# Score and second-pass products of the eight-wide attentions: from 128 contracted rows to the 64 that hold the head's strip

## The chip, the cores and the metric

One Trainium2 chip, eight cores, one program on all of them. Two cores share one of the four sequences: each computes most of the network for its whole sequence and the last attentions and experts for its own 256 tokens. The metric is the device time of the slowest core in microseconds, the median over runs.

## What is computed

A decoder of four layers on x of 4 x 512 x 128. Each layer adds a self-attention, a cross-attention to 77 context rows and a feed-forward part to the residual stream, each on a layer norm of it. In outline:

```python
x = x + L0_attn(_layernorm(x))     # 16 heads of 8, causal, with a slope per head on the distance
x = x + L0_xattn(_layernorm(x), ctx_1024)            # 16 heads of 8, squared relu in place of softmax
x = x + L0_ffn(_layernorm(x))
x = x + L1_attn(_layernorm(x))     # 16 heads of 8, full
x = x + L1_xattn(...)              # heads of 64
x = x + L1_ffn(_layernorm(x))
x = x + L2_attn(_layernorm(x))     # 16 heads of 8: first causal ("g"), then a window of 32 ("l")
...                                # L2_xattn, L2_ffn, L3_attn: heads of 64, Fourier, heads of 64
x = x + L3_xattn(ctx_1024, ctx_1024, _layernorm(x), mask)   # 16 heads of 8
x = x + L3_ffn(_layernorm(x))
```

A softmax attention with heads of eight is, for each of the 16 heads, as in L3_xattn:

```python
logits = jnp.einsum('bhqd,bhkd->bhqk', qh, kh) / jnp.sqrt(DEPTH)      # DEPTH = 8
logits = logits + mask * -1000000000.0
attn = jax.nn.softmax(logits, axis=-1)
out = jnp.einsum('bhqk,bhkd->bhqd', attn, vh)
```

Everything is float32.

## The kernel before

Thirteen sub-layers run one after the other, each as one block in which TensorE, VectorE, ScalarE, GpSimd and the DMA queue have their own list of steps and wait for each other's semaphores. The five softmax attentions with heads of eight are L0_attn, L1_attn, L2_attn_g, L2_attn_l and L3_xattn. `Attention` builds all of them (`wide` is false there; it is true for heads of 64, and `relu` is true for L0_xattn).

**Operands.** A head's query has 32 rows, its *strip*: three roundings of the eight features, the row of the maximum, slopes and mask features. Four heads share 128 rows. The keys stand so in `k_parts` (128 rows, four heads, per 512 keys). The queries stand in `q_heads`: each head has its own 512 columns over all 128 rows, its strip in place `pos % 4` and zeros in the other 96 rows. So a product over 128 rows gives that head's scores alone.

**Steps.** A head is scored twice. The *score* step (L1544, for the context L1535) has queries as weights and keys streaming; VectorE takes the row maxima out of it into `guard_thin` (L1762). For a pair of heads the *guard* step (L1563) transposes those maxima, and VectorE and ScalarE copy them into the maximum's row of `q_heads` (L1770, L1812). The *expo* step, the second pass (L1600), has the keys as weights and the queries streaming; ScalarE takes the exponential out of it (L1848) into the tiles that the trace calls `p` and `v`. In the causal ones GpSimd clears the later keys (L1001). The *value* step (L1639) multiplies by values: four heads at a time on 32 columns each. Scores and expos each have two PSUM banks and wait for the reader of the last but one.

Masks are added by products of their own: an identity of bf16 over 128 rows as weights or streaming against the mask. In the causal attentions one such product of 128 columns follows every score (L1547). In L2_attn_l one stands ahead of the scores of two query tiles (L1539) and one ahead of the second pass of two key tiles (L1588). L1_attn and L3_xattn have none. Between the steps late operands are made by products of 32, 1 and 2 rows (L1133 to L1142), and at the start of a block `keep_warm` (L553) issues products of bf16 whose results nobody reads.

**Order.** `plan_quads` writes one list of steps and all engines follow it: two expos, a few scores ahead, a guard when a pair is scored, value steps two pairs behind. TensorE runs it in order. `rows(pos)` gives the 32 rows of a head's strip.

Of the kernel before, what the change touches and what calls it, by code (L numbers as in the profile page):

```python
# [47 lines left out]
class Pack:  # L48
# [11 lines left out]
    def array(self):  # L60
        out = np.zeros((128, self.width), self.parts[0].dtype)
        for (col, wide, rows), a in zip(self.at.values(), self.parts):
            out[:rows, col:col + wide] = a
        return out


def strips(w, order, extra=None):

    rows = w.shape[0]
    out = np.zeros((rows, len(order), STRIP), w.dtype)  # L70
    for n in range(COPIES):
        out[:, :, 1 + 8 * n:9 + 8 * n] = w.reshape(rows, -1, 8)[:, order, :]
    for feature, v in (extra or {}).items():
        out[:, :, feature] = v[:, order]
    return out.reshape(rows, -1)
# [603 lines left out]
class Attention:  # L679
# [41 lines left out]
    def rows(self, pos):  # L721

        return slice(STRIP * (pos % 4), STRIP * (pos % 4) + STRIP)

    def q_col(self, pos):
        return pos % RING * N if self.wide else pos * self.nq
# [771 lines left out]
    def attend_tensor(self, e):  # L1498

        co, s = self.sub.core, self.sub.s  # L1500
        ps = co.ps
        for step in self.steps:
# [11 lines left out]
            elif kind == "score":  # L1514
                _, pos, t, _ = step
                if not self.wide and pos % 4 == 0 and t == self.score_steps[0] and pos:

                    self.operand_wait(e, pos // 4)
                r, q, k = slice(0, 128), co.q_heads if not self.wide else co.q_high, \
                    co.k_parts if not self.wide else co.k_both  # L1520
                if self.wide:

# [4 lines left out]
                qc = self.q_col(pos)  # L1527
                bank = ps[:, SCORE_BANK + n % 2, :]
# [3 lines left out]
                if t == ("ctx",):  # L1532
                    kc = self.k_col(pos, "ctx")
                    for i in range(self.tiles):
                        last = e.matmul(bank[:, i * 80:i * 80 + 80], q[r, qc + i * 128:qc + i * 128 + 128],  # L1535
                                        k[r, kc:kc + 80], start=True, stop=True, skip_group_check=True)
# [4 lines left out]
                for i, qt in enumerate(t if t != ("ctx",) else ()):  # L1541
                    first, m, mc, mask = self.score_keys(qt)
                    kc, at = self.k_col(pos, 0) + first, self.score_cols(i, m).start
                    last = e.matmul(bank[:, at:at + m], q[r, qc + qt * 128:qc + qt * 128 + 128], k[r, kc:kc + m],  # L1544
                                    start=self.pattern != "local", stop=mask is None, skip_group_check=True)
                    if mask is not None:
                        last = e.matmul(bank[:, at + mc:at + mc + mask.shape[1]], co.identity_b[:, :], mask,  # L1547
                                        start=False, stop=True, skip_group_check=True)
                last.then_inc(s["score"], 1)
            elif kind == "guard":  # L1550
                u = step[1]

                e.wait_ge(s["maximum"], self.upto[("score", u)])
                if self.own and self.ctx:

                    e.wait_ge(s["guard_ready"], u + 1)
                if n >= 1:

                    e.wait_ge(s["guarded"], n * self.guards)
                g = self.guard()  # L1560
                m = g.shape[3]
                for i in range(self.tiles):
                    last = e.transpose(ps[0:m, TURN_BANK, i * 128:i * 128 + 128], g[:, u % 2, i, :],  # L1563
                                       co.c("identity"))
                last.then_inc(s["guard_turned"], 1)
            elif kind == "expo":
                _, pos, tiles, _ = step
                u = self.unit_of[pos]
                if n >= 2:

                    e.wait_ge(s["relu" if self.relu else "probs"], n - 1)
                if self.relu and n == 0:

                    e.wait_ge(s["keep_ready"], 1)
                if self.relu and pos % 4 == 0 and pos and tiles == self.step_tiles[0]:
                    self.operand_wait(e, pos // 4)
                if not self.relu:

                    e.wait_ge(s["guarded"], (u + 1) * self.guards)
                if self.wide and n == 0:  # L1580
                    e.wait_ge(s["taken_v"], self.taken(4, "v"))
                    e.wait_ge(s["taken_s"], self.taken(4, "s"))
                if self.ones and n == 0:

                    e.wait_ge(s["filled"], 3)
                if self.pattern == "local":
                    end = self.places(tiles)[-1].stop
                    e.matmul(ps[:, EXPO_BANK + n % 2, 0:end], co.identity_b[:, :], co.masks_b["local_t"][:, 0:end],  # L1588
                             start=True, stop=False, skip_group_check=True)
                for t, place in zip(tiles, self.places(tiles)):  # L1590
                    first, m, mask = self.expo_queries(t)
                    bank = ps[:, EXPO_BANK + n % 2, place]
                    kc, qc = self.k_col(pos, t), self.q_col(pos) + first
                    if self.wide:
                        e.matmul(bank, co.k_both[:, kc:kc + 128], co.q_high[:, qc:qc + m], start=True, stop=False,  # L1595
                                 skip_group_check=True)
                        last = e.matmul(bank, co.k_high[0:65, kc:kc + 128], co.q_low[0:65, qc:qc + m], start=False,  # L1597
                                        stop=mask is None, skip_group_check=True)
                    else:
                        last = e.matmul(bank, co.k_parts[:, kc:kc + 128], co.q_heads[:, qc:qc + m],  # L1600
                                        start=self.pattern != "local", stop=mask is None, skip_group_check=True)
                    if mask is not None:
                        last = e.matmul(bank[:, 0:mask.shape[1]], co.identity_b[:, :], mask, start=False,
                                        stop=True, skip_group_check=True)
                last.then_inc(s["expo"], 1)
            elif kind == "value":
                if not self.wide:
                    self.value_quad(e, step)
                    continue
                _, pos, tiles, _ = step  # L1610
                g = pos // self.per_group

                if n == 0:
                    e.wait_ge(s["taken_s"], self.taken(len(self.jobs + self.late), "s"))
                e.wait_ge(s["probs"], n + 1)
                opens, closes = tiles == self.step_tiles[0], tiles == self.step_tiles[-1]
                if opens and g >= 2:

                    e.wait_ge(s["lifted"], 2 * g - 2)
                for t, place in zip(tiles, self.places(tiles)):  # L1620
                    first, m, _ = self.expo_queries(t)
                    keys = self.ctx_rows if t == "ctx" else 128
                    last = e.matmul(ps[:, VALUE_BANK + g % 2, first:first + m], co.v[0:keys, self.v_cols(pos, t)],  # L1623
                                    self.probs(n)[0:keys, place], start=opens and t == tiles[0],
                                    stop=closes and t == tiles[-1], skip_group_check=True)
                last.then_inc(s["valued"], 1)
# [1024 lines left out]
```

## Time and profile before

| | |
|---|---|
| median of 3 runs | 1026.38 us (1018.08 to 1071.15) |
| profiled execution, its time | 1023.74 us |
| its span on the slowest core, core 7 | 1022.0 us |
| spans of the cores | 1001.8 to 1022.0 us |
| TensorE busy | 897.5 us (88%), 4300 products, 4300 weight loads |
| VectorE, ScalarE, GpSimd busy | 605.7 (59%), 514.5 (50%), 76.9 us (8%) |
| second pass, heads of eight (L1600) | 288 products, 114.5 us, 431 ns each |
| score, heads of eight (L1544) | 256 products, 100.3 us, 417 ns each |

The time of a run is that of the slowest core, the profile is that core's. TensorE's products are pipelined: one is counted from its issue to its end while the next already streams, so the sum of its times is more than its work. A weight load (PEld) overlaps the product before it where it can. The granted clock is TensorE's: 1.00 is 2.4 GHz and 0.50 is 1.2 GHz; a number between is a mean over a stretch, or a throttled stretch of one die. The slice row of the page shows it at 0.7 to 1.0 in most slices.

### The profile page before, as it was taken

What the parts mean: (1) busy time and instruction counts of PE and PEld (TensorE: products, weight loads), DVE (VectorE), ACT (ScalarE), POOL (GpSimd) and SP (SyncE); (2) the same over time, 40 slices, a digit from 0 to 9 for tenths busy, and PEclk for the clock granted to TensorE, in tenths of its full rate; (3) what the DMA queues carried; (4) which work ended last, traced back from release to release, by engine and by line L of the source; (5) the groups of instructions that cost most, each with busy time, mean ns of one, the idle gap of its engine ahead of it and who ended that gap; (6) DMA issues with size and microseconds to landing.
All of it is one profiled execution on the core that took longest, in us unless ns stands there. A gap on an engine that the chain in (4) does not pass through costs nothing. (4 is left out here: it accounts for less than half of the span.)

```text
span 1022.0 us, 12715 instructions; the slowest of 8 cores (1001.8 to 1022.0 us)
## 1 busy us (share of the span) xinstructions
PE 897.5 (88%) x4300; PEld 536.1 (52%) x4300; DVE 605.7 (59%) x1386; ACT 514.5 (50%) x1043; POOL 76.9 (8%) x181
## 2 busy tenths in 40 slices
PE   1999888889989889989978998888799988899988
PEld 0554535544434445546633554376355555776667
DVE  2673463667727676776437763675767545784434
ACT  1365453345656766654322554344665516774432
POOL 2223000000003000000030232000200000001000
PEclk9998797968999999999987887789999989999579
DMA  4000200200000000000020000000000030003100
GB/s 136 1 1 1 87 11 22 79 6 0 2 1 23 1 0 1 1 1 1 1 65 1 1 1 19 38 1 9 0 1 1 1 119 0 2 1 116 60 1 6
DMA packets 3485, 20.81 MB, mean 20 GB/s; under 512 B 657, under 2 KB 1246, under 8 KB 2654
## 3 DMA queue, kind: packets, MB, share of 16 engines
q1 hardware_dynamic: 3422, 20.00, 6.0%
q8 instruction: 36, 0.59, 0.2%
q14 instruction: 27, 0.22, 0.1%
HBM read 19.87 MB, written 0.13 MB: 20 GB/s over the span
## 5 line engine op out<-in xcount | busy, mean ns | idle before, releaser
L1848 ACT ACTIVATE p<-ps 128x512 f32<-128x512 f32 (+5 forms) x212 | 111.5, 533 | 108.4 <-PE ps L1597 81.0
L1762 DVE TENSOR_REDUCE guard_thin<-ps 128x1 f32<-128x512 f32 (+4 forms) x256 | 119.0, 494 | 53.5 <-PE ps L1547 27.8
L1623 PE MATMUL ps<-p,v 128*128 128x512 f32 (+5 forms) x368 | 147.4, 499 | 0.0
L553 PE MATMUL ps<-idle,identity_b 128*128 128x512 bf16 x336 | 112.5, 456 | 12.1 <-PEq L1931 8.1
L1600 PE MATMUL ps<-q_heads,k_parts 128*128 128x512 f32 (+4 forms) x288 | 114.5, 431 | 5.4 <-ACT v L1848 2.6
L1848 ACT ACTIVATE v<-ps 128x512 f32<-128x512 f32 (+4 forms) x180 | 81.2, 475 | 55.3 <-PE ps L1600 52.8
L1595 PE MATMUL ps<-q_high,k_both 128*128 128x512 f32 (+4 forms) x184 | 108.0, 588 | 0.9 <-DVE q_low L1776 0.8
L1544 PE MATMUL ps<-k_parts,q_heads 128*128 128x512 f32 (+4 forms) x256 | 100.3, 417 | 4.7 <-DVE guard_thin L1762 4.2
L1762 DVE TENSOR_REDUCE guard_wide<-ps 128x1 f32<-128x512 f32 (+1 forms) x128 | 82.0, 655 | 15.6 <-PE ps L1544 8.7
L1600 PEld LDWEIGHTS ps<-q_heads,k_parts 128*128 128x128 f32 x288 | 58.6, 215 | 55.5 <-ACT v L1848 31.0
L1791 DVE RECIPROCAL sums<-sums 128x128 f32<-128x128 f32 x64 | 60.6, 948 | 20.1 <-ACT sums L1828 19.5
L1623 PEld LDWEIGHTS ps<-p,v 128*128 128x128 f32 (+1 forms) x368 | 65.2, 192 | 13.2 <-ACT p L1848 3.4
L1544 PE MATMUL ps<-k_both,q_high 128*128 128x512 f32 (+1 forms) x128 | 65.0, 514 | 7.5 <-DVE guard_wide L1762 3.1
L1544 PEld LDWEIGHTS ps<-k_parts,q_heads 128*128 128x128 f32 x256 | 52.7, 213 | 29.1 <-DVE guard_thin L1762 20.1
L553 PEld LDWEIGHTS ps<-idle,identity_b 128*128 128x128 bf16 x336 | 36.2, 113 | 60.3 <-issue 48.9
L1597 PE MATMUL ps<-q_low,k_high 65*128 65x512 f32 (+4 forms) x184 | 65.3, 356 | 0.0
L1639 PE MATMUL ps<-v 128*32 128x512 f32 (+4 forms) x432 | 58.3, 518 | 2.2 <-DVE v L1783 1.6
L1595 PEld LDWEIGHTS ps<-q_high,k_both 128*128 128x128 f32 x184 | 35.6, 193 | 25.4 <-issue 19.5
L1407 DVE TENSOR_TENSOR k_both<-ps,k_both 64x512 fp32r<-64x512 f32 (+1 forms) x56 | 32.2, 574 | 27.3 <-ACT k_both L1369 26.2
L1597 PEld LDWEIGHTS ps<-q_low,k_high 65*128 65x128 f32 x184 | 35.4, 192 | 22.5 <-issue 22.5
L1327 PE MATMUL ps<-xt,weights_odd 128*128 128x512 f32 x64 | 34.3, 623 | 7.4 <-DVE q_low L1407 6.2
L1196 DVE CAST q_heads<-ps 32x512 fp32r<-32x512 f32 (+1 forms) x48 | 30.5, 636 | 15.2 <-PE ps L1142 14.8
(346 smaller groups left out, 1493.1 us busy)
## 6 DMA issues: line engine op xcount, KB each, us to landing
gate_up<-in_L_ffn_gate_up SPq DMA_DIRECT2D x1, 2816.0 KB, 16.0
weights_odd<-in_L_ffn SPq DMA_DIRECT2D x1, 2135.0 KB, 9.6
weights_odd<-in_L_attn SPq DMA_DIRECT2D x1, 2113.0 KB, 8.9
weights_odd<-in_L_xattn SPq DMA_DIRECT2D x1, 2050.0 KB, 8.1
weights_odd<-in_L_ffn SPq DMA_DIRECT2D x1, 1540.0 KB, 8.2
weights_odd<-in_L_xattn SPq DMA_DIRECT2D x1, 1359.0 KB, 7.7
weights_even<-in_L_xattn SPq DMA_DIRECT2D x1, 832.5 KB, 5.7
weights_odd<-in_L_attn_g SPq DMA_DIRECT2D x1, 816.5 KB, 5.2
```

The source lines that it names most:

```text
L553: e.matmul(self.ps[:, bank, :], self.identity_b[:, :], self.idle[:, :], start=True, stop=True, skip_group_check=True)
L1327: last = e.matmul(bank[:, 0:src.shape[1]], w("wq" if kind == "q" else "wk")[:, at], src, start=True, stop=True, skip_group_check=True)
L1407: e.tensor_tensor(low, self.pair_source(kind, pair)[rows, 0:n], high, ALU.subtract).then_inc(s["low"], 1)
L1544: last = e.matmul(bank[:, at:at + m], q[r, qc + qt * 128:qc + qt * 128 + 128], k[r, kc:kc + m], start=self.pattern != "local", stop=mask i ...
L1595: e.matmul(bank, co.k_both[:, kc:kc + 128], co.q_high[:, qc:qc + m], start=True, stop=False, skip_group_check=True)
L1597: last = e.matmul(bank, co.k_high[0:65, kc:kc + 128], co.q_low[0:65, qc:qc + m], start=False, stop=mask is None, skip_group_check=True)
L1600: last = e.matmul(bank, co.k_parts[:, kc:kc + 128], co.q_heads[:, qc:qc + m], start=self.pattern != "local", stop=mask is None, skip_group ...
L1623: last = e.matmul(ps[:, VALUE_BANK + g % 2, first:first + m], co.v[0:keys, self.v_cols(pos, t)], self.probs(n)[0:keys, place], start=opens ...
L1639: last = e.matmul(co.ps[STRIP * i:STRIP * i + STRIP, VALUE_BANK + q // 2, first:first + m], co.v[:, self.v_cols(4 * q + i, t)], self.probs ...
L1762: last = e.tensor_reduce(g[:, qt:qt + 1], bank[:, self.score_cols(i, m)], AX.X, ALU.max, negate=True)
L1791: link(e.reciprocal(sums, sums))
L1848: e.activation(self.probs(n)[0:keys, 0:m], bank, ACT.Exp, scale=self.scale).then_inc(s["probs"], 1)
```

## The change

`half_rows(pos)` gives the 64 rows in which the head's strip lies: 0 to 63 for the first two heads of four, 64 to 127 for the other two. For heads of 64 and for L0_xattn it gives all 128. Score products over own keys and over the context, and the products of the second pass, take both operands from these rows. The rows left out hold zeros in `q_heads`. The order of instructions on every engine, their waits, the tiles and the number of columns are the same: 2213 rows of the program on TensorE's list before and after.

```diff
+    def half_rows(self, pos):
+
+        if self.wide or self.relu:
+            return slice(0, 128)
+        return slice(64 * (pos % 4 // 2), 64 * (pos % 4 // 2) + 64)
...
-                r, q, k = slice(0, 128), co.q_heads if not self.wide else co.q_high, \
+                r, q, k = self.half_rows(pos), co.q_heads if not self.wide else co.q_high, \
                     co.k_parts if not self.wide else co.k_both
...
-                        last = e.matmul(bank, co.k_parts[:, kc:kc + 128], co.q_heads[:, qc:qc + m],
+                        r = self.half_rows(pos)
+                        last = e.matmul(bank, co.k_parts[r, kc:kc + 128], co.q_heads[r, qc:qc + m],
                                         start=self.pattern != "local", stop=mask is None, skip_group_check=True)
```

The score products use `r` as before: `q[r, ...]` and `k[r, ...]` in L1535 and L1544.

## Rows read from the trace of the kernel before

**Rows 1.** Busy time by stretch, core 7: length, engines busy (instructions), clock, DMA share, GB/s.

```profile
34.00:102.00 68.00, 63.22 (x371) 34.84 (x374) 39.45 (x78) 37.06 (x83) 18.01 (x62) 0.93 0.00 1
214.00:297.00 83.00, 77.45 (x321) 35.26 (x320) 53.09 (x86) 47.33 (x84) 0.00 (x0) 0.89 0.00 1
557.00:627.00 70.00, 65.98 (x364) 37.01 (x366) 39.64 (x78) 35.11 (x79) 18.06 (x63) 0.77 0.00 1
662.00:706.00 44.00, 39.19 (x367) 32.32 (x365) 26.47 (x78) 21.48 (x48) 0.00 (x0) 0.90 0.00 1
945.00:970.00 25.00, 22.98 (x110) 16.37 (x112) 10.91 (x31) 11.09 (x31) 0.00 (x0) 0.57 0.15 62
```

**Rows 2.** Waits, 44 to 94 us: waiter, releaser, us in total, times, longest.

```profile
DVE guard_thin L1762 <- PE ps L1547: 10.8, 22, 1.0
...
PEld ps L1600 <- ACT v L1848: 4.4, 6, 0.8
```

**Rows 3.** L2_attn_g: second-pass products on core 1 and 7; TensorE and clock on core 1.

```profile
L1600 PE MATMUL ps<-q_heads,k_parts x64: 274/386/580, 556.7 to 609.6; 128*128 128x512 f32 x16, 128*128 128x384 f32 x16, 128*128 128x256 f32 x16, 128*128 128x128 f32 x16
...
L1600 PE MATMUL ps<-q_heads,k_parts x64: 334/464/689, 567.4 to 626.3; 128*128 128x512 f32 x16, 128*128 128x384 f32 x16, 128*128 128x256 f32 x16, 128*128 128x128 f32 x16
...
546.00:610.00 64.00, 58.84 (x365) 0.98 0.01 1
```

**Rows 4.** Weight loads in order of time, L1_attn: start, us, operands, [idle before <-releaser].

```profile
251.95 0.42 PEld L1563 LDWEIGHTS ps<-consts,guard_thin 128*128 128x128 f32 x4 [0.35 <-DVE guard_thin L1762]
...
253.99 0.19 PEld L1600 LDWEIGHTS ps<-q_heads,k_parts 128*128 128x128 f32 x1 [0.84 <-ACT p L1848]
254.10 0.19 PEld L1544 LDWEIGHTS ps<-k_parts,q_heads 128*128 128x128 f32 x1
254.34 0.19 PEld L1600 LDWEIGHTS ps<-q_heads,k_parts 128*128 128x128 f32 x1
...
259.96 0.18 PEld L1142 LDWEIGHTS ps<-spreading 2*128 2x128 f32 x1
260.51 0.19 PEld L1544 LDWEIGHTS ps<-k_parts,q_heads 128*128 128x128 f32 x1 [0.37 <-issue]
```

**Rows 5.** Products in order of time, at three places (rows*columns of the weights, then streamed).

```profile
28.58 0.48 PE L1162 MATMUL ps<-weights_odd,consts 1*128 1x128 f32 x2
...
29.41 0.48 PE L1162 MATMUL ps<-weights_odd,consts 1*128 1x128 f32 x2
...
31.32 0.47 PE L1133 MATMUL ps<-q_high,spreading 32*128 32x512 f32 x1
...
95.77 1.94 PE L1639 MATMUL ps<-v 128*32 128x512 f32 x8
...
260.19 0.40 PE L1142 MATMUL ps<-spreading 2*128 2x512 f32 x1
```

**Rows 6.** Weight loads of a score and of the mask behind it, L0_attn.

```profile
60.37 0.19 PEld L1544 LDWEIGHTS ps<-k_parts,q_heads 128*128 128x128 f32 x1
60.66 0.10 PEld L1547 LDWEIGHTS ps<-causal_b,identity_b 128*128 128x128 bf16 x1
```

**Rows 7.** TensorE alone by stretch, core 7: length, busy (products), clock, DMA.

```profile
29.00:33.40 4.40, 4.40 (x22) 1.00 0.00 0
33.50:36.90 3.40, 3.37 (x12) 0.50 0.00 0
...
95.00:106.00 11.00, 10.30 (x49) 0.50 0.01 1
```

**Rows 8.** L0_xattn on core 1 and core 2: second-pass products; TensorE and clock.

```profile
L1600 PE MATMUL ps<-q_heads,k_parts x16: 495/503/578, 116.2 to 132.5; 128*128 128x512 f32 x16
...
L1600 PE MATMUL ps<-q_heads,k_parts x16: 495/686/987, 123.0 to 144.0; 128*128 128x512 f32 x16
...
116.00:133.00 17.00, 15.28 (x65) 1.00 0.01 2
...
123.00:144.50 21.50, 21.17 (x65) 0.68 0.00 1
```

## The prediction

> **What bounds the kernel now.** The sub-layers run one after the other, so a change inside five of them is priced there. I first read the busy time of the engines from each one's first score to its last second-pass product [rows 1]: 68, 83, 70, 44 and 25 us, together 290 of the 1022 us. The reader is to see that no engine is full. TensorE's 9 in 10 counts each product to its end while the next one already streams, VectorE and ScalarE stand at 5 to 6 in 10. Then I read who waits for whom in 50 us of L0_attn [rows 2]: TensorE's weight loads of the second pass stand 4.4 us for ScalarE's exp, while VectorE's maximum stands 10.8 us for the causal mask behind the score. It is a ring of three engines, two banks deep on each side, and TensorE works through it in program order, so a delay on TensorE is partly hidden in its own waits and partly passed on.
>
> How much is passed on, two cores show. In L2_attn_g core 1 needed 52.9 us from its first to its last second-pass product (556.7 to 609.6) at a granted clock of 0.98; core 7 needed 58.9 us (567.4 to 626.3) at 0.77 [rows 1, 3]. A clock slower by 1.27 made the same work longer by 1.11. If all of TensorE's time followed its clock, 0.11 / 0.27 = 0.4 of a delay on TensorE would come out at the end; if only two thirds do (the streaming and the loads, not the fixed ways to PSUM and back), it is 0.6. I take 0.6; the bounds are 0.4 and 1.
>
> **The change, part by part.** 560 products (256 scores over own keys, 32 over the context, 272 of the second pass) get operands of 64 rows in place of 128. Order, waits, columns and everything on the other engines stay. So three things can change: the time of a product and of its weights, what stands between two products of different height, and the clock.
>
> *The product itself: nothing.* It streams the same 128 to 512 columns. Weights of 2 rows load in 0.18 us where those of 128 rows take 0.19 [rows 4], so 64 rows gain nothing either.
>
> *Between two products.* Where the form stays, TensorE loads the next weights beside the running product: the loads of a 128-row score and of the second pass behind it come at 254.10 and 254.34, 0.24 us for 512 columns [rows 4]. Where the form changes this stops. The product of 2 rows that starts at 260.19 [rows 5] is followed by a load of 128 rows only at 260.51, after 0.37 us of waiting for nothing that the profile shows [rows 4]. A load is done 0.11 us later (253.99 to 254.10 in the same rows, the time until the next load may start), so the next product streams from 260.62, 0.43 us after the last one in place of 0.24: 0.2 us for the switch. A second place says the same: two products of 1 row start at 28.58 and the next two at 29.41, with two of 128 rows and of the same 128 columns between [rows 5]; four products and two switches take 0.83 us, where the loads of four transposes of that size are through in 0.42 [rows 4]. Again 0.2 us a switch. These rows show 1 and 2 rows against 128; 64 against 128 occurs nowhere, so the price lies between 0 and 0.20 us, and I take the upper end, as both places pay it in full. The Trainium skill, TensorEngine Tiling (Array Packing), Key Properties, says that changing the tiling mode, not just the tile, drains TensorE, and lists 2x row tiling as a mode; by that rule each switch is paid. At the lower end, with no switch paid, the sum below loses its first term, 39 us.
>
> In the order of TensorE's products the form (rows by columns, in steps of 32, 64, 128) changes 58 times in L0_attn, 58 in L1_attn, 44 in L2_attn_g, 26 in L2_attn_l and 28 in L3_xattn before; with the change 176, 96, 162, 146 and 51 times. That is 118 + 38 + 118 + 120 + 23 = 417 more. The reason is seen in [rows 6]: score, causal mask, second pass. Score and second pass become 64 rows, the mask stays an identity product of 128 rows, so each score is left and re-entered over a switch. 184 of the 417 lead into such a mask (64 + 64 + 56). Its bf16 weights load in 0.10 us against 0.19 [rows 6], and even now it is not loaded ahead beside a long score, so there I take half, 0.10 us (bounds 0 and 0.20). 184 x 0.10 + 233 x 0.20 = 18 + 47 = 65 us on TensorE, and 0.6 of it is **39 us**: 10 each in L0_attn and L2_attn_g, 11 in L2_attn_l, 5 in L1_attn, 3 in L3_xattn. With 0.4 it is 26 us, with all of it 65. Behind a held product stand, in TensorE's queue, the next score, the value products and the guard's transposes, and behind these VectorE's maximum and ScalarE's exp.
>
> *The clock.* A busy TensorE is not enough for 2.4 GHz (granted 1.00): from 95 to 106 us it is busy 10.3 of 11 us and has 0.50, which is 1.2 GHz, while core 1 has 0.98 in L2_attn_g with TensorE busy 58.8 of 64 [rows 3, 7]. What it did before the falls differs in form: up to 33.4 us, with the clock about to fall at 33.5, it was busy without a pause (4.4 of 4.4 us), on products of 1 row between those of 128, then of 32 rows [rows 5, 7]; the stretch from 95 to 106 us opens with values of 32 columns [rows 5], as most of it goes on. So long runs that fill a part of the array ran into the lower level. Scores and second pass, half of the work in these stages, now fill half of it. How far that goes can't be told from rows of full or nearly empty products; I take it that three stages lose the clock for two thirds of their work. L2_attn_l, whose masks stay full, I leave as it is, and L3_xattn is at 0.57 already [rows 1].
>
> The price comes from L0_xattn, which the change leaves alone. Core 1 needs 16.3 us (116.2 to 132.5) at 1.00, core 2 needs 21.0 us (123.0 to 144.0) at 0.68 [rows 8]. 0.68 means (1 - 0.68) / 0.5 x 21 = 13.4 us at the lower level, which cost 4.7 us: 0.35 of each us, so work at 1.2 GHz takes 1 / 0.65 = 1.54 times its time. L0_attn: 68 + 10 us, two thirds, x 0.54 = 28. L1_attn: 83 us of which (1 - 0.89) / 0.5 x 83 = 18 are at the lower level now, so 65 + 5, two thirds, x 0.54 = 25. L2_attn_g: on core 7 70 us at 0.77; on core 1's time and clock (64 us [rows 3]) it would be (64 + 10) x 1.54 = 114 all at 1.2 GHz against 70 + 10 = 80; two thirds of the difference are 23. Together **76 us**. None of it is one bound, all three stages and L2_attn_l wholly at the lower level (42 + 38 + 34 + 25 = 139) the other.
>
> **The sum.** The profiled execution took 1023.7 us, of which 1022.0 is the span; the median of the three runs is 1026.4. 1023.7 + 39 + 76 = 1139 us.
>
> **Rivals.** *The clock holds, the switches cost.* 1023.7 + 39 = 1063 us, from 1050 (0.4 passed on) to 1089 (all). For it: score and second pass still fill half of the array, and the products ahead of the falls in [rows 5, 7] were thinner than that. Against it: L1_attn has the clock at 0.89 now with full products [rows 1], so there is little to spare.
>
> *Halves run side by side* (the other side: not slower). Neighbouring heads in the plan often lie in different halves: 96 times (22 + 39 + 25 + 10) a product of one half directly follows one of the other. If TensorE streams these together, as products on different 32 columns run beside each other (eight of 512 columns in 1.94 us at 1.2 GHz [rows 5]; one after the other they would stream for 3.4), and nothing drains, 96 x 0.24 x 0.6 = 14 us go: 1010 us. It takes both, and is decided by the switch: from 0.055 us a switch on, 417 of them eat the 23 us of TensorE's time that it brings. The Trainium skill, TensorEngine Tiling (Array Packing), Key Properties, has it that different tiles can load weights and multiply in parallel; no run here shows two row tiles at once.
>
> *Nothing happens.* The switch between 64 and 128 rows is free, the halves don't meet, the clock stays: 1024 us. Against it stand all switches of [rows 4, 5].
>
> **How the numbers follow.** The forecast (switches and a lost clock) has 0.62, switches alone 0.23, nothing 0.09, halves side by side 0.06. The range 1050 to 1190 takes in the first rival whole and the forecast up to 127 of the clock's 139 us; left out are the two others and 0.04 above. Over 2% slower, about what a measurement of this kernel can tell from no change, is over 1047: the forecast and nearly all of the first rival, 0.83. Within 2% are the other two rivals and the low end of the first, 0.13. Over 2% faster would need more than the 14 us: 0.04.
>
> **What would show it.** Right: loads of the mask and of the products behind it that wait for nothing shown, some 0.1 and 0.2 us each, in L0_attn, L2_attn_g and L2_attn_l; a granted clock near 0.5 in much of L0_attn, L1_attn and L2_attn_g; the other sub-layers unchanged. Wrong: loads of a 128-row mask that start as early after a 64-row score as now, two half products that start within less than 0.1 us of each other, or a granted clock in those stages as before. If the clock stays, the time is near 1063; if L2_attn_l falls too, near 1164.

## The result, and the profile after

The changed kernel takes 1188.97 us (median of 4 runs, 1176.86 to 1190.67) against 1031.35 before (now 4 runs, 1018.08 to 1071.15): 1.160 times as long, 95% interval 1.150 to 1.169. Medians take in all runs; the ratios and their intervals, here and below, leave out runs that a lower clock of a whole die made longer. The profiled execution took 1188.66 us, with a span of 1186.9 us on core 6. Lines have moved: the score is L1550 now, its causal mask L1553, the second pass L1607, the masks of L2_attn_l L1545 and L1594, the guard L1569.

From the page of the changed kernel: busy time of the engines, the granted clock in the 40 slices, and two of the costliest groups (busy us, mean ns of one | idle before, and what ended it).

```profile
PE 1074.3 (91%) x4300; PEld 597.7 (50%) x4300; DVE 610.5 (51%) x1386; ACT 518.0 (44%) x1043; POOL 77.4 (7%) x181
...
PEclk9555597955658999999985556755688887899569
...
L1607 PE MATMUL ps<-q_heads,k_parts 64*128 64x512 f32 (+5 forms) x288 | 153.9, 582 | 6.5 <-ACT v L1855 2.5
...
L1607 PEld LDWEIGHTS ps<-q_heads,k_parts 64*128 64x128 f32 (+1 forms) x288 | 75.4, 285 | 103.8 <-issue 55.8
```

The number of instructions and the work of VectorE and ScalarE are those of before. A second-pass product is counted with 582 ns in place of 431. Its weight loads stand 103.8 us, 55.8 of them for nothing that the profile shows, where before they stood 55.5 us, most of it for ScalarE. The slices have long rows of 5.

Where the time lies is read from each stage, from its first score to its last second-pass product, on core 1, as cores 6 and 7 stood at 0.81 over some 160 us of both profiles, at different places. Before and after (length, TensorE busy and products, clock, DMA, GB/s): L0_attn, L1_attn, L2_attn_g, L2_attn_l, L3_xattn.

```profile
32.30:97.10 64.80, 59.78 (x367) 0.99 0.00 1
...
206.60:286.80 80.20, 74.11 (x322) 0.95 0.00 1
546.90:609.60 62.70, 57.54 (x358) 0.98 0.01 1
643.20:684.20 41.00, 35.70 (x335) 0.98 0.01 1
925.20:948.70 23.50, 22.01 (x104) 0.57 0.02 7
```

```profile
34.50:137.80 103.30, 101.67 (x367) 0.55 0.00 1
...
248.80:363.10 114.30, 109.21 (x320) 0.54 0.00 1
622.10:725.60 103.50, 101.87 (x358) 0.50 0.00 1
760.70:847.30 86.60, 85.95 (x335) 0.50 0.00 0
1090.00:1116.40 26.40, 25.54 (x103) 0.50 0.00 1
```

The five grew by 38.5, 34.1, 40.8, 45.6 and 2.9 us, together 161.9 of the 167.7 us by which this core's span grew (1001.8 to 1169.5). On this core they now run almost wholly at 1.2 GHz, L2_attn_l too, and that stage grew most. (On all cores the granted clock is 0.50 in L2_attn_l and 0.50 to 0.55 in L0_attn and L2_attn_g; L1_attn varies from 0.51 to 0.70.) TensorE is "busy" 85.95 of 86.6 us in L2_attn_l: a busy share alone doesn't tell the clock.

What answers to [rows 2], waits of L0_attn on core 6, 40 to 130 us (us, times, longest); one more wait of the stretch of [rows 2] in the kernel before; and weight loads of L2_attn_l on core 6 after the change.

```profile
DVE guard_thin L1769 <- PE ps L1553: 39.1, 46, 2.7
...
PEld ps L1553 <- issue: 16.9, 48, 0.5
...
PEld ps L1607 <- ACT v L1855: 4.1, 4, 1.2
```

```profile
PEld ps L1547 <- issue: 3.5, 19, 0.3
```

```profile
790.05 0.10 PEld L1594 LDWEIGHTS ps<-local_t_b,identity_b 128*128 128x128 bf16 x1
790.43 0.50 PEld L1607 LDWEIGHTS ps<-q_heads,k_parts 64*128 64x128 f32 x2 [0.28 <-issue]
791.07 0.10 PEld L1545 LDWEIGHTS ps<-local_b,identity_b 128*128 128x128 bf16 x1
```

TensorE's loads and products wait 10 us in these 90 for the other engines, where before it was 15 in 50; VectorE's maximum waits 39.1 us for TensorE, before 10.8. The loads of the mask stand for nothing that the profile shows ("issue") 48 times, 0.35 us each. They did so before, 19 times in 50 us and 0.18 us each, so the forecast's sign for the change of form is there as a growth by 0.17 us, at the lower clock, where the forecast had some 0.1. In L2_attn_l the weights of 64 rows come 0.38 us after the mask's, when its 320 columns have streamed (0.27 us at 1.2 GHz), and a step from mask to mask takes 1.02 us.

### The profile page after: what moved, and what is told of

The parts are those of the page before. It is cut to its first block and busy times, and to the rows that moved or that the text cites. A ratio compares the mean times of both kernels' runs of the same rounds, so it can differ in the third digit from the quotient of the medians.

```text
span 1186.9 us, 12715 instructions; the slowest of 8 cores (1152.1 to 1186.9 us)
## 1 busy us (share of the span) xinstructions
PE 1074.3 (91%) x4300; PEld 597.7 (50%) x4300; DVE 610.5 (51%) x1386; ACT 518.0 (44%) x1043; POOL 77.4 (7%) x181
## 5 line engine op out<-in xcount | busy, mean ns | idle before, releaser
L1769 DVE TENSOR_REDUCE guard_thin<-ps 128x1 f32<-128x512 f32 (+4 forms) x256 | 123.2, 496 | 165.4 <-PE ps L1553 88.0
L1607 PE MATMUL ps<-q_heads,k_parts 64*128 64x512 f32 (+5 forms) x288 | 153.9, 582 | 6.5 <-ACT v L1855 2.5
L1630 PE MATMUL ps<-p,v 128*128 128x512 f32 (+5 forms) x368 | 156.0, 524 | 0.0
L1550 PE MATMUL ps<-k_parts,q_heads 64*128 64x512 f32 (+4 forms) x256 | 136.7, 566 | 0.6 <-DVE guard_thin L1769 0.6
L1607 PEld LDWEIGHTS ps<-q_heads,k_parts 64*128 64x128 f32 (+1 forms) x288 | 75.4, 285 | 103.8 <-issue 55.8
L1601 PE MATMUL ps<-q_high,k_both 128*128 128x512 f32 (+4 forms) x184 | 112.5, 612 | 0.9 <-DVE q_low L1783 0.8
L1550 PEld LDWEIGHTS ps<-k_parts,q_heads 64*128 64x128 f32 x256 | 71.3, 296 | 43.9 <-issue 35.5
L1769 DVE TENSOR_REDUCE guard_wide<-ps 128x1 f32<-128x512 f32 (+1 forms) x128 | 82.2, 656 | 19.5 <-PE ps L1550 10.8
L1646 PE MATMUL ps<-v 128*32 128x512 f32 (+4 forms) x432 | 84.5, 717 | 2.2 <-DVE v L1790 1.6
L1630 PEld LDWEIGHTS ps<-p,v 128*128 128x128 f32 (+1 forms) x368 | 68.0, 200 | 13.9 <-ACT p L1855 3.8
L1550 PE MATMUL ps<-k_both,q_high 128*128 128x512 f32 (+1 forms) x128 | 67.7, 535 | 6.7 <-DVE k_both L1413 2.6
L1603 PEld LDWEIGHTS ps<-q_low,k_high 65*128 65x128 f32 x184 | 36.8, 200 | 24.5 <-issue 24.5
L1270 ACT ACTIVATE q_heads<-ps 32x512 fp32r<-32x512 f32 (+1 forms) x36 | 19.9, 554 | 61.4 <-PE ps L1148 61.2
```

The costliest lines, as they stand in the source:

```text
L1607: last = e.matmul(bank, co.k_parts[r, kc:kc + 128], co.q_heads[r, qc:qc + m], start=self.pattern != "local", stop=mask is None, skip_group ...
L1646: last = e.matmul(co.ps[STRIP * i:STRIP * i + STRIP, VALUE_BANK + q // 2, first:first + m], co.v[:, self.v_cols(4 * q + i, t)], self.probs ...
L1769: last = e.tensor_reduce(g[:, qt:qt + 1], bank[:, self.score_cols(i, m)], AX.X, ALU.max, negate=True)
```

## The experiments

Two causes are to be told apart, for L2_attn_l above all: products that fill half of the array (A), and the changes of form at which TensorE stands still, the *drains* of the texts below (C). The rows below are in the form of the windows above.

**One stage alone, and all but it.** `half_rows` gives 128 rows for every stage but one, and the other way round.

```diff
-        if self.wide or self.relu:
+        if self.wide or self.relu or self.pattern != "local":     # e1; == "local" in e2
```

> 64 rows in L2_attn_l alone, all other stages with 128. Theory A (products of half the rows cost the clock in whatever stage they make up most of): L2_attn_l is entered with the full clock, loses it by itself and takes 85 to 87 us in place of 41 to 43, at a granted clock near 0.5; the total rises by 43 to 46 us to about 1076. Rival B (the forecast's step: its masks of 128 rows keep the clock, the fall in the changed kernel is carried over from L2_attn_g): clock above 0.9, L2_attn_l 50 to 54 us, total about 1042.

1075.78 us against 1023.71, ratio 1.045 (1.035 to 1.055). L2_attn_l on core 2 and on core 4:

```profile
656.90:735.30 78.40, 77.20 (x335) 0.59 0.00 0
```

```profile
651.10:737.70 86.60, 85.95 (x335) 0.50 0.00 1
```

Five cores have 78.4 us at 0.59, less than A's 85 to 87, three have 84.1 to 86.6; the total is A's. The stage loses the clock by itself, and B falls. Which of the two, A or C, takes it this run doesn't tell, as it has both. Core 2 still has the full clock from 664 to 670 us, so there the price of a change can be read without it: that stretch and weight loads in it, then weight loads on core 1 of the kernel before, at 0.98.

```profile
664.00:670.00 6.00, 5.68 (x29) 1.00 0.00 0
```

```profile
664.92 0.10 PEld L1545 LDWEIGHTS ps<-local_b,identity_b 128*128 128x128 bf16 x1
665.16 0.29 PEld L1550 LDWEIGHTS ps<-k_parts,q_heads 64*128 64x128 f32 x2
665.54 0.10 PEld L1594 LDWEIGHTS ps<-local_t_b,identity_b 128*128 128x128 bf16 x1
```

```profile
662.19 0.10 PEld L1539 LDWEIGHTS ps<-local_b,identity_b 128*128 128x128 bf16 x1
...
662.53 0.10 PEld L1588 LDWEIGHTS ps<-local_t_b,identity_b 128*128 128x128 bf16 x1
```

From mask to mask it is 0.62 us in place of 0.34. Two changes cost 0.28 us, 0.14 each, on TensorE. The Trainium skill, TensorEngine Tiling (Array Packing), Key Properties, says that a change of the tiling mode drains TensorE; the trace agrees, with this price. At 1.2 GHz a step takes 1.02 us (above), of which its 640 columns (320 of the mask, twice 160) stream 0.53; so a change there costs about 0.24 us, as an estimate from these two numbers.

> 64 rows in all stages of the change except L2_attn_l, which has 128 again. Theory A: L2_attn_l is back at 41 to 48 us, the first microseconds at the lower clock that L2_attn_g leaves behind; total 1189 - 43 = about 1146. Rival B (the low clock is carried over): L2_attn_l stays at 55 us or more, total 1155 or more.

1139.85 us, ratio 1.116 (1.111 to 1.121). L2_attn_l on core 1:

```profile
763.90:806.20 42.30, 36.99 (x336) 0.95 0.00 1
```

On all cores it is 41.8 to 42.3 us at 0.95 or 0.96, though L2_attn_g ran at 0.50 just before. So the 45 us of L2_attn_l stand by themselves. The rest of the change gives 1139.85, where the forecast without its 11 us for this stage is 1128.

**Half filled, without and with changes of form.** Only the first two heads of every four take fewer rows.

```diff
-        if self.wide or self.relu:
+        if self.wide or self.relu or pos % 4 // 2:
             return slice(0, 128)
-        return slice(64 * (pos % 4 // 2), 64 * (pos % 4 // 2) + 64)
+        return slice(0, 65)                                       # e3; slice(0, 64) in e4
```

> The first two heads of every four contract over rows 0 to 64 (65 rows, one more than half, which the array takes in the form of 128), the other two over 128: 280 of the 560 products are half filled, and the form never changes more often than in the kernel before. Theory A (rows in use set the clock): L0_attn, L1_attn, L2_attn_g and L2_attn_l lose part of the clock, total 1060 to 1110. Rival C (the time goes to the drains at a change of form, and the clock falls because TensorE stands still there): no drain, no loss, total 1026 to 1040.

> The same with 64 rows for the first two heads of every four: 280 products of 64 rows and 339 more changes of form than before (417 in the changed kernel). Theory A: the granted clock falls as with 65 rows, and the changes of form add up to 339 x 0.16 x 0.6 = 33 us to its time. Rival C: 339 of 417 drains cost 339 / 417 of the 158 us, total about 1160, while 65 rows cost nothing.

With 65 rows 1040.53 us, ratio 1.018 (1.010 to 1.026); with 64 rows 1121.71 us, ratio 1.100 (1.092 to 1.108). L0_attn, L1_attn, L2_attn_g and L2_attn_l on core 1, 65 rows first:

```profile
34.70:103.10 68.40, 63.58 (x367) 0.92 0.00 1
...
215.70:305.60 89.90, 86.12 (x322) 0.77 0.00 1
566.00:635.30 69.30, 64.67 (x358) 0.84 0.00 1
669.40:710.40 41.00, 35.71 (x335) 0.98 0.00 1
```

```profile
34.30:131.40 97.10, 95.23 (x366) 0.64 0.00 1
...
244.80:344.60 99.80, 95.84 (x320) 0.76 0.00 1
604.50:694.90 90.40, 88.62 (x358) 0.67 0.00 1
729.80:788.80 59.00, 57.53 (x334) 0.71 0.00 1
```

With 65 rows the total lies between the forecasts of C (up to 1040) and A (from 1060), with 64 rows between A's (some 33 us above the run with 65) and C's 1160. One row less, in a form of its own, costs 81 us more. The 339 changes take 0.24 us each of the total, more than the 0.14 that one costs at the full clock; the clock falls too in the three stages with masks. In L1_attn the clock is the same in both (0.77 and 0.76), and its 66 more changes take 9.9 us, 0.15 each. A alone doesn't hold: L2_attn_l keeps its clock (0.98) with half of its products at 65 rows, and has 0.71 with 64, where the rows in use are the same but for one. C alone doesn't either: L1_attn falls to 0.77 (0.77 to 0.84 on all cores, 0.89 to 0.95 before) without more changes of form than before.

**Changes of form alone.** All products of the kernel before keep 128 rows; a product of 2 columns over the 64 rows of the half whose queries are zero is added to the same sum. So there are 192 short products more, besides the changes.

```diff
+                    if mask is not None and self.pattern == "causal" and not self.wide:
+                        o = self.other_rows(pos)
+                        e.matmul(bank[:, at:at + 2], q[o, qc + qt * 128:qc + qt * 128 + 128], k[o, kc:kc + 2],
+                                 start=False, stop=False, skip_group_check=True)
                     if mask is not None:
...                                                  # in L2_attn_l behind the last product of a step
```

> All products over 128 rows as before; only the changes of form are put back: ahead of each causal mask, and behind the last product of each step of L2_attn_l, stands one product of 2 columns over the 64 rows of the other half, where the queries are zero (192 of them; 186, 172 and 146 changes of form in L0_attn, L2_attn_g and L2_attn_l, where the changed kernel has 176, 162 and 146; L1_attn as before). Theory C (a change of form makes TensorE stand, and the standing costs the time and the clock): L0_attn 95 to 109 us, L2_attn_g 90 to 103, L2_attn_l 70 to 87, clocks of 0.5 to 0.7, total 1110 to 1150. Theory A (half-filled products cost the clock, the changes only their drain): the clock stays above 0.85, each of the three stages grows by 10 to 17 us, total 1050 to 1075.

1136.58 us (1133.15 to 1186.88) against 1024.57. L0_attn and L2_attn_l on core 0, then these two with L2_attn_g between them on core 2:

```profile
33.00:149.80 116.80, 114.95 (x432) 0.54 0.00 1
...
729.90:817.00 87.10, 86.45 (x399) 0.50 0.00 1
```

```profile
33.90:137.50 103.60, 101.26 (x428) 0.66 0.00 1
...
588.90:676.90 88.00, 85.31 (x421) 0.78 0.00 1
710.80:765.10 54.30, 52.16 (x399) 0.99 0.01 1
```

The total is C's: changes of form take the clock from full products. Not everywhere: L2_attn_g keeps 0.72 to 0.79 on the eight cores and takes 88 to 94 us, where the changed kernel has 0.50 to 0.53 and 100 to 104, with about as many changes. That the short products themselves take the clock this run can't exclude; the fall of L2_attn_l from 65 to 64 rows (e3, e4) came without them. L2_attn_l shows both terms apart, with the same instructions on two cores of one run. Cores 2 and 6 keep the clock and need 54.3 and 54.5 us; that is 13.3 more than the 41.0 before, for 120 more changes and the 64 short products that make them. Cores 0, 1, 5 and 7 have 0.50 to 0.53 and need 84.3 to 87.2, about as the changed kernel (86.6); cores 3 and 4 lie between, 79.1 at 0.59. The clock is worth 87.1 - 54.3 = 32.8 us in this stage, a factor of 1.60. Why some cores keep it stays open: core 2 had 0.50 in its first 1.4 us of the stage (710.8 to 712.2) and rose from there.

**Half rows with few changes.** The mask products of the softmax attentions with heads of eight are left out, 192 in all (not 160, as the second expectation below has it), once with 64 rows and once with 128.

```diff
                     first, m, mc, mask = self.score_keys(qt)
+                    mask = mask if self.wide else None
...
-                if self.pattern == "local":                       # the masks of L2_attn_l, twice
+                if False:
```

> The changed kernel with the mask products of the eight-wide softmax attentions left out (it computes without masks), so that 64-row products follow each other: 96, 96, 82 and 51 changes of form in L0_attn, L1_attn, L2_attn_g and L2_attn_l in place of 176, 96, 162 and 146. Theory A: the clock is near 0.5 in all four, and they are longer than with 128 rows and no masks by 20 us or more each, together by 90 or more. Theory C: with few changes the clock stays above 0.8 in L0_attn, L2_attn_g and L2_attn_l, and these are longer than with 128 rows and no masks by less than 12 us each.

> The kernel before with the same mask products left out, to set beside the run with 64 rows and no masks: 58, 58, 44 and 26 changes of form. Both theories: clock 0.8 or more in L0_attn, L1_attn and L2_attn_g, total 990 to 1026 (160 mask products fewer on TensorE).

With 64 rows 1123.55 us, ratio 1.103 (1.087 to 1.120); with 128 rows 1028.49, ratio 1.007 (1.003 to 1.012). The four stages on core 1, 64 rows first:

```profile
33.00:125.80 92.80, 89.38 (x303) 0.50 0.00 1
...
238.20:346.10 107.90, 102.50 (x320) 0.59 0.00 1
608.70:697.10 88.40, 85.09 (x293) 0.50 0.00 1
731.10:783.90 52.80, 51.52 (x272) 0.50 0.00 1
```

```profile
34.00:98.80 64.80, 58.60 (x303) 0.92 0.00 1
...
214.10:296.30 82.20, 76.00 (x321) 0.91 0.00 1
557.80:620.20 62.40, 55.44 (x295) 0.94 0.00 1
653.70:700.40 46.70, 42.28 (x273) 0.68 0.00 1
```

A holds in the first three: +28, +26 and +26 us at 0.50 to 0.59, with 38 more changes each, far fewer than the 118 of the changed kernel in L0_attn and L2_attn_g. Over all four it is 86 us, short of the 90. In L2_attn_l the comparison fails: with 128 rows it loses the clock too (0.57 on seven cores, 51.6 to 51.8 us), once its masks are gone. Fewer products, longer stage, and a total above the 990 to 1026 that was expected. So the masks of 320 full columns did keep the clock there, as the forecast had it.

**Halves side by side.** 64 rows in L0_attn, L1_attn and L2_attn_g; heads are paired across the halves, scores and second pass take them in turn.

```diff
-            self.units = [(h, h + 1) for h in range(0, heads, 2)]
+            self.units = [(h, h + 2) for q in range(0, heads, 4) for h in (q, q + 1)]
...
-... [(p, t) for p in range(self.heads) for t in self.score_steps]
+... [(p, t) for unit in self.units for t in self.score_steps for p in unit]
...
-                    slot += [(p, tiles[i]) for p in self.units[2 * q + odd]]
+                    slot += [(p, tiles[i]) for p in self.units[2 * q + odd][::-1]]
```

> 64 rows in L0_attn, L1_attn and L2_attn_g with the heads in another order: the two heads of a pair lie in opposite halves, and scores and second pass take halves in turn, so that a second-pass product and the score behind it lie in opposite halves (160 adjacent pairs in place of 86); L2_attn_l and L3_xattn keep 128 rows. Changes of form as in the changed kernel in these three stages. Theory D (two halves stream side by side and together fill the array): L1_attn at 75 to 90 us, L0_attn and L2_attn_g 80 to 100, total 1050 to 1110. Theory A with halves that count one by one: stages as in the run with all but L2_attn_l (104 to 109, 103 to 120, 103), total about 1140.

1120.96 us, ratio 1.089 (1.073 to 1.105), between the forecasts of D and A. L0_attn, L1_attn and L2_attn_g on core 2, and products of L1_attn there in order of time:

```profile
33.10:137.80 104.70, 101.84 (x366) 0.50 0.00 1
248.70:340.90 92.20, 82.58 (x321) 0.74 0.00 1
601.90:700.10 98.20, 95.47 (x357) 0.50 0.00 1
```

```profile
300.81 0.49 PE L1607 MATMUL ps<-q_heads,k_parts 64*128 64x512 f32 x1
300.81 0.72 PE L1550 MATMUL ps<-k_parts,q_heads 64*128 64x512 f32 x2
301.15 0.39 PE L1607 MATMUL ps<-q_heads,k_parts 64*128 64x512 f32 x1
```

A second-pass product and the score of the other half start together, and the next two of them 0.34 us later, where two products of 512 columns, one after the other, stream 0.43 us at 2.4 GHz. The Trainium skill, TensorEngine Tiling (Array Packing), Key Properties, says that different tiles can load weights and multiply in parallel; the trace agrees. It is worth little: at the same 0.50 L2_attn_g takes 98.2 us in place of 103.5 (e2), 5.3 us less, with 46 such pairs in its trace in place of 22. L0_attn at 0.50 takes 104.7 in place of 109.3 (core 2 of the changed kernel), 4.6 us less. L1_attn has 92.2 to 96.1 us on the eight cores against 98 to 118 in the changed kernel, at a clock of 0.70 to 0.74 against 0.51 to 0.70, and is still longer than the 80 to 83 before.

> The order of heads of the run with opposite halves, all products over 128 rows: what the order does by itself. If the order is worth nothing: L0_attn 65 to 68 us, L1_attn 80 to 83, L2_attn_g 63 to 69, total as before within 10 us. If it is the order that made L1_attn there 92 to 96 us in place of 103 to 120: L1_attn here below 78 us.

This order with 128 rows throughout (`half_rows` returns `slice(0, 128)`) takes 1017.24 us against 1021.05 beside it, ratio 0.994 (0.990 to 0.998): the only version here that is faster than both kernels, by 0.6%. L1_attn on core 1 is 83.0 us, so the order alone doesn't explain the 92.2 above. L2_attn_g there is 61.5 us in place of 62.7, so some of the 5.3 us above may come from the order.

**More work for the clock.** Two bf16 products of 192 columns behind each mask of L2_attn_l in the changed kernel, in its score and in its second pass.

```diff
+                    for _ in range(2):
+                        e.matmul(bank[:, 2 * LOCAL:512], co.identity_b[:, :], co.idle[:, 0:512 - 2 * LOCAL], start=True,
+                                 stop=True, skip_group_check=True)
```

> The changed kernel with work added in L2_attn_l alone: behind each of its 64 masks two products of bf16 over 128 rows and 192 columns into unused columns of the same bank, 128 products that nobody reads, no further change of form. At the full clock they stream 128 x 192 / 2.4 GHz = 10 us, at 1.2 GHz 20 us. If the clock is what made the stage 87 us long, and TensorE gets it back when it has more full work: 60 to 70 us at 0.85 or more, total about 1168. If the drains alone set the stage, or the clock stays where it is: 95 to 108 us at 0.5, total about 1205.

1203.49 us, ratio 1.183 (1.180 to 1.187). L2_attn_l on core 0:

```profile
754.00:860.80 106.80, 106.15 (x461) 0.50 0.00 0
```

The added products cost 20 us, their time at 1.2 GHz, and the clock doesn't come back (0.50 to 0.55 on all cores). The sums of this stage come out without its masks here; its columns and order are as described. So this many full columns more between the drains didn't make up for them.

## Why the prediction was right or wrong, point by point

The direction was right, and so were the two terms of the sum, changes of form and a lost clock. But the clock's term was put at nothing in one stage, for a reason that didn't hold, and the time lies 50 us over the forecast.

- **The step that failed: "L2_attn_l, whose masks stay full, I leave as it is."** The forecast gave this stage 11 us for its changes of form and nothing for the clock; it grew by 45.6. That is 34.6 of the 47 us by which the five stages (161.9) exceed the forecast's 115. The reason behind it was half right. The full masks keep the clock of this stage while the form seldom changes (without them it falls, e7), but 120 more changes of form take it away, on six of eight cores with products of 128 rows too (e5), and more full columns don't bring it back (e9). The forecast let a change of form cost its own time only; here it also cost the clock.
- **"So long runs that fill a part of the array ran into the lower level":** this reading of [rows 5, 7] doesn't carry that far. At the first place products of 1 row and of 128 rows alternate, two by two, from 28.27 to 31.32 us, so the fall behind them fits changes of form as well. At the second the clock had 1.00 from 94.2 to 94.9 us and 0.52 from 94.9 to 96.0, so it fell ahead of the values of 32 columns at 95.77; the last products before the fall, at 93.69 and 94.87, have weights of 128 rows and 128 columns. That half rows cost the clock was right in L0_attn, L1_attn and L2_attn_g (e6), for a reason that these rows don't show.
- **"Three stages lose the clock for two thirds of their work":** they lost it nearly throughout, 0.55, 0.54 and 0.50. L0_attn grew by 38.5 us (forecast 10 + 28), L1_attn by 34.1 (5 + 25), L2_attn_g by 40.8 (10 + 23), so the sum was low by 4 us in L1_attn and by 8 in L2_attn_g. That L0_attn met its 38 is luck: nine tenths of it were cold, (1 - 0.55) / 0.5, and at the forecast's price that would be 10 + 78 x 0.9 x 0.54 = 48 us. More time was cold than forecast, and the two terms together cost less than forecast for it. The text's own bound, all of it cold, comes out nearer, 1023.7 + 39 + 139 = 1202, but by luck too: it has 52, 43 and 44 us for the three stages, 26 too many, and 36 for L2_attn_l, 10 too few. The forecast's "near 1164" for a fall of L2_attn_l was too low by 25 us: 10 of them in that stage, 12 in L1_attn and L2_attn_g.
- **The change of form:** 0.10 us into a mask and 0.20 in front of other operands, 0.15 on average in L2_attn_l; measured 0.14 (e1) and 0.15 (e3 and e4 in L1_attn). What comes through at the full clock was 13.3 us where the forecast had 11. Of 120 x 0.14 = 17 us that is 0.8, within the bounds of 0.4 and 1 and above the 0.6 that was taken. The price is that of the full clock; at 1.2 GHz it is about 0.24 (e1), which the forecast left out.
- **The price of the clock:** 1.54 was taken from L0_xattn; L2_attn_l shows 1.60, and L0_attn less than 1.54 if its changes of form cost what was forecast (above), so one stage's price doesn't carry over to another.
- **"The product itself: nothing":** at the full clock a step of L2_attn_l takes 0.62 us with 64 rows (e1, at 664.92), and the stage with the changes alone and 128 rows keeps to 54.3 us; no gain of the shorter product shows.
- **L3_xattn:** +2.9 us for a forecast of 3. A part of it is the clock, 0.57 before and 0.50 after on core 1: core 3, at 0.50 in both, grew by 1.9 us (24.5 to 26.4).
- **Rivals.** Switches alone: the clock didn't hold in any stage. Halves side by side: the mechanism is there, against the forecast, which had listed it as a sign of error. In the changed kernel, on core 6 in L1_attn, these two start together:

```profile
287.65 0.79 PE L1607 MATMUL ps<-q_heads,k_parts 64*128 64x512 f32 x1
287.65 0.79 PE L1550 MATMUL ps<-k_parts,q_heads 64*128 64x512 f32 x1
```

But its second condition, that nothing drains, isn't met: the changes cost 0.14 us where 0.055 was the point from which they decide.

Not settled: in L0_attn and L2_attn_g half rows with few changes (e6) lose nearly the whole clock, and changes with full rows (e5) lose most of it in L0_attn and about half in L2_attn_g, so how the changed kernel's loss divides between them can't be told.

## What to carry to other kernels

Before products are cut to the rows that they need, count how often the form then changes between neighbours; each change stopped TensorE for some 0.14 us at 2.4 GHz, and many of them cost the clock on top, which was worth two and a half times as much in L2_attn_l (32.8 against 13.3 us). Few changes are no remedy by themselves: three stages of half rows with 38 more changes each still lost the clock (e6), and letting opposite halves meet won back some 5 us each in L0_attn and L2_attn_g (e8). No version with 64 rows was as fast as the kernel before, and a product that reads zeros over all 128 rows loaded its weights and streamed its columns as fast as one of fewer rows. Price the clock in every stage that the change touches, the ones that look safe too.

## What the runs showed of the hardware that was not expected

- The same instructions took 54.3 us at 0.99 on one core and 87.1 us at 0.50 on another, in one execution (e5).
- 65 rows against 64 in the same products: 1040.53 against 1121.71 us.
- Leaving out work made a stage longer: L2_attn_l without its masks, 128 rows, 46.7 to 51.8 us in place of 41.0 (e7), and the whole kernel 0.7% slower.
- Products over opposite halves of the rows start at the same time (the changed kernel on core 6 at 287.65, e8 at 300.81).
